# Graph attention on one core: VectorE reads one of two operands from PSUM, and ScalarE makes small copies

## The chip, the cores and the metric

The kernel runs on one core of a Trainium2 chip. The metric is the device time of the whole program in microseconds. Engines are called PE (TensorE), VectorE, ScalarE, GpSimd and SP (SyncE, which here only issues DMAs).

## What is computed

One graph attention layer behind a layer norm, over 6250 nodes with 256 features and 106,250 directed edges, sorted by their target `dst`:

```python
h = relu(layernorm(x))
z = h @ W.T
logits = z[src] @ a_src + z[dst] @ a_dst + edge_attr_64 @ a_e
e = leaky_relu(logits, 0.2)
m = segment_max(e, dst)
ex = exp(e - m[dst])
denom = segment_sum(ex, dst)
out = x + segment_sum((ex / denom[dst])[:, None] * z[src], dst)
```

## The kernel before, in words

**Node stage** (until about 61 us). It normalizes `x` and keeps for every node a row of 258 values: `h`, a 1 and `s` = `h` times W.T a_src. The rows go to a table in DRAM. Of the target side value `d` = `h` times W.T a_dst, PE makes the part for 20 of the 50 node tiles; the other 30 are the *late dots* (`late_d`, line 1138), which VectorE makes at the start of the edge stage, each a `tensor_tensor_reduce` of `hs` and `uv_bc[:, 1, :]`, 125x256, both in SBUF. `d` then goes through DRAM to be laid out by windows, is turned by PE, and is split into three bf16 parts, `d3`.

**Edge stage** (`sorted_path`). There are 49 windows of 128 nodes and 49 blocks of 17 chunks of 128 edges. Step k loads block k and sums window k - 1. Every engine runs its own queue over the steps, written out by hand in the order of the code: four steps, a loop that is unrolled four times, and the last steps. Waits are on semaphores.

- *GpSimd* gathers node rows for every edge: 17 indirect DMAs a step, 128 rows of 258 floats each (line 854), 831 in all, into a ring of four slots. It waits for `slot_free` and for `index`, which ScalarE writes two steps ahead.
- *SP* loads `ef` (edge features), `dst_bc` (targets as int16, copied over all partitions) and `dst_wide` (targets of a block as 17 rows of 256 int32, with 64 neighbours at either side) two steps ahead, once `prepared` says that VectorE has used the old ones.
- *ScalarE* in step k: `index` for k + 2 (L968); `agg` = the sums of window k - 2 divided by `den` (L996); the copy `aggT` of its transpose from PSUM (L999); `ex` = exp(`below`) (L1003); then `one_hots(k + 2)`: `apart` = |node number - target| (L981) and `is_dst` = relu(1 - `apart`) (L986), three instructions each.
- *PE* in step k: `sums` (L895), 34 weighted chunks of window k - 1 in five parts, with `agg`'s transposes (L920) and the product with W (L928) between them; `wide` (L912), which turns `r` so that a block's logits lie along 17 rows; the turn back of `top` (L950); `targets(k + 1)` (L881), which picks `d` of each edge's target with `is_dst`.
- *VectorE* in step k: `den` (L1068, L1070); `d_dst` and `rel` (L1073, L1075); `numbers(k + 2)` and `d_parts(k + 2)` (L1023, L1029), small copies of three node numbers and of three windows of `d3` for ScalarE and PE; `r` = gathered `s` + `ee` (L1083), which waits for the gathers of the step; two scans over the turned `r` that find the maximum of each target's edges (L1092, L1094), `top` (L1098), `both`, `leaky`, `below` (L1090 to L1108); 29 weight matrices `wts` (L1060); the output `o` (L1120); and `edge_terms(k + 1)`: `fall` = each target less its right neighbour (L1036), zero where the neighbours are the same node, `ef_a` (L1040), `cut` = `fall` times a big number (L1043), which the scans add, and `ee` (L1046).

The table of attention weights `ae` and the `iota` that the weights compare with already lie in PSUM (`held_ps`). `general_path` does not run with sorted targets.

The lines that the change touches are `fall` and its operand, the late dots, and the two small copies:

```python
nc.vector.tensor_tensor(fall[:], dst_wide[:, h, 0:WIDE - 1], dst_wide[:, h, 1:WIDE],
                        ALU.subtract).then_inc(fall_made, 1)
```

Of the kernel before, what the change touches and what calls it, by code (L numbers as in the profile page):

```python
# [614 lines left out]
def sorted_path(nc, g):  # L615
# [19 lines left out]
    WIDE = CH + 2 * HALO  # L635
# [17 lines left out]
    with ExitStack() as ctx:  # L653
# [43 lines left out]
        z_ps = ps("z_ps", [WN, F])  # L697
        aggT_ps = ps("aggT_ps", [128, KF, WN])
        d_ps = ps("d_ps", [CH, 2, 512])
# [28 lines left out]
        id_kept = sem("id_kept")  # L728
        d3_kept = sem("d3_kept")
        apart_made = sem("apart_made")  # L730
        is_dst_made = sem("is_dst_made")
        d_summed = sem("d_summed")
        d_kept = sem("d_kept")
        fall_made = sem("fall_made")
        scanned = sem("scanned")
# [13 lines left out]
        aggT_kept = sem("aggT_kept")  # L749
# [40 lines left out]
        with nc.Block() as block:  # L790
# [174 lines left out]
            def _(act):  # L965
                def indices(k):
# [5 lines left out]
                         (slice(GE + LEFT * CH, None), slice(GE - RIGHT * CH, GE), 2))  # L972

                def one_hots(k):

                    h = k.c % 2
                    act.wait_ge(loaded[h], loads_to(k))
                    wait(act, is_dst_made, k.times(3))
                    wait(act, id_kept, k.times(1, 1))
                    for to, of, w in views:  # L980
                        nc.scalar.activation(apart[:, to], dst_bc[0:WN, h, of], ACT.Abs, scale=-1.0,  # L981
                                             bias=id_now[:, h, w:w + 1]).then_inc(apart_made, 1)
                    wait(act, d_summed, k.times(1))
                    act.wait_ge(apart_made, k.times(3, 3))
                    for to, of, w in views:
                        nc.scalar.activation(is_dst[:, to], apart[:, to], ACT.Relu, scale=-1.0,  # L986
                                             bias=one_col[:]).then_inc(is_dst_made, 1)

                def one(k):
# [3 lines left out]
                    if has(k, -2, NW):  # L993
                        wait(act, den_made, k.times(2, -2))
                        wait(act, agg_turned, k.times(1, -2))
                        nc.scalar.mul(agg[:], acc[:, h, 0:F], den[:, 1:2]).then_inc(agg_made, 1)  # L996
                        wait(act, agg_turned, k.times(1, -1))
                        wait(act, z_made, k.times(1, -2))
                        nc.scalar.copy(aggT[:].rearrange("p k n -> p (k n)"),  # L999
                                       aggT_ps[:].rearrange("p k n -> p (k n)")).then_inc(aggT_kept, 1)  # L1000
                    if has(k, 0, NB):
                        wait(act, below_made, k.times(1, 1))
                        nc.scalar.activation(ex[:, h, :], below[:], ACT.Exp).then_inc(ex_made, 1)  # L1003
                    if has(k, 2, NB):
                        one_hots(k.plus(2))

                def body():
                    indices(Step(0))
                    indices(Step(1))
                    act.wait_ge(one_set, 1)  # L1010
                    one_hots(Step(0))
                    one_hots(Step(1))
                    steps(act, one)
# [4 lines left out]
            def _(dve):  # L1018
                def numbers(k):

                    h = k.c % 2
                    wait(dve, apart_made, k.times(3, -3))
                    nc.vector.tensor_copy(id_now[:, h], node_id[:, bass.ds(k.times(1), 3)]).then_inc(id_kept, 1)  # L1023

                def d_parts(k):

                    h = k.c % 2
                    wait(dve, d_summed, k.times(1, -1))
                    nc.vector.tensor_copy(d3_now[:, h], d3[:, bass.ds(k.times(1), 3), :]).then_inc(d3_kept, 1)  # L1029

                def edge_terms(k):
# [3 lines left out]
                    wait(dve, fall_made, k.times(2))  # L1035
                    nc.vector.tensor_tensor(fall[:], dst_wide[:, h, 0:WIDE - 1], dst_wide[:, h, 1:WIDE],  # L1036
                                            ALU.subtract).then_inc(fall_made, 1)
# [26 lines left out]
                def one(k):  # L1064
# [6 lines left out]
                    if has(k, 0, NB):  # L1071
# [3 lines left out]
                        nc.vector.tensor_copy(rel[:, h, :], rel_all[:, bass.ds(k.times(G), G)]).then_inc(rel_kept, 1)  # L1075
                    if has(k, 2, NB):
                        numbers(k.plus(2))
                        d_parts(k.plus(2))
                    if has(k, 0, NW):
# [44 lines left out]
                def body():  # L1124
# [7 lines left out]
                    dve.wait_ge(r_cleared, 1)  # L1132
                    numbers(Step(0))
                    numbers(Step(1))
                    for n, t in enumerate(late_d):
                        if n >= 2:
                            dve.wait_ge(d_made, n - 1)
                        nc.vector.tensor_tensor_reduce(product[:, n % 2, :], hs[:, t, 0:F], uv_bc[:, 1, :], 1.0, 0.0,
                                                       ALU.mult, ALU.add, d_all[:, t:t + 1]).then_inc(d_made, 1)
# [16 lines left out]
                    dve.wait_ge(split, 5)  # L1156
                    d_parts(Step(0))
                    d_parts(Step(1))
                    steps(dve, one)

# [270 lines left out]
```

## Time and profile before

| | |
|---|---|
| median of 3 runs | 1151.79 us (1149.98 to 1151.8) |
| profiled execution | 1150.6 us, its span 1148.8 us |
| busy of the span | PE 78%, VectorE 72%, GpSimd 72%, ScalarE 40% |
| mean share of the DMA engines' time, both big queues | 34.5% and 25.1% |
| weights L1060 on VectorE | 1407 of 399 ns |
| sums L895 on PE | 2814 of 423 ns |
| gathers L854 on GpSimd | 831 of 951 ns |

The span is the time between the first and the last instruction that the profiler saw; the execution's own time has 1.8 us around it. Busy shares say little here, since four engines take turns: what counts is which engine's wait ends last in a step.
### The profile page before, as it was taken

How to read it: one execution, taken by the hardware profiler on the slowest of the kernel's cores; microseconds unless marked ns; L12 is line 12 of the kernel's file. 1: busy time of each engine (PE TensorE's matmuls, PEld its weight loads, DVE VectorE, ACT ScalarE, POOL GpSimd, SP SyncE). 2: the span in 40 equal slices, each digit the busy share in tenths (PEclk: the TensorE clock that was granted, in tenths of full speed). 3: DMA queues.
4: the chain of work that ended last, by engine and by line, in shares of the span. 5: the costliest groups of instructions: out<-in, count | busy, mean ns of one | idle time of the engine just before them, and what ended most of it. 6: DMA issues, size and time to landing. Idle time of an engine off the chain costs nothing.

```text
span 1148.8 us, 16837 instructions
## 1 busy us (share of the span) xinstructions
PE 894.5 (78%) x4885; PEld 720.3 (63%) x4885; DVE 823.8 (72%) x2629; ACT 461.1 (40%) x575; POOL 821.4 (72%) x897
## 2 busy tenths in 40 slices
PE   4603788887888788788788788788888788788886
PEld 3602666666666666676667576666666567666665
DVE  6864577677686777686786786786776786876864
ACT  5635253353353443343443443433533533533500
POOL 1757777777777777777777777777777777777760
PEclk9556888988989989988989898889889898898898
DMA  9576555755656656656656556557556556566540
GB/s 251 182 222 190 151 155 158 199 155 160 195 154 175 182 154 180 177 154 175 180 156 194 159 153 190 167 159 196 156 160 195 154 160 196 153 170 188 151 110 17
DMA packets 174533, 193.43 MB, mean 168 GB/s; under 512 B 124212, under 2 KB 139634, under 8 KB 173873
## 3 DMA queue, kind: packets, MB, share of 16 engines
q0 software_dynamic: 39888, 109.82, 34.5%
q1 hardware_dynamic: 131938, 82.16, 25.1%
q10 hardware_dynamic: 2682, 1.15, 0.5%
q8 instruction: 11, 0.18, 0.1%
q14 instruction: 14, 0.11, 0.0%
HBM read 179.97 MB, written 13.52 MB: 168 GB/s over the span
## 4 chain that ended last, share of the span: by engine, by line
POOL 54%; issue 20%; PE 9%; DVE 9%; ACT 1%; DMA 0%; POOLq 0%; DVEq 0%; ACTq 0%
POOL gathered_rows L854 54%; PE acc L895 8%; DVE wts L1060 7%; PE z_ps L928 1%; DVE ef_a L1040 1%; DMA gathered_rows<-node_table,index 0%; PE aggT_ps L920 0%; ACT agg L996 0%; PE turn_bank L912 0%; DVE o L1120 0%; DVE fall L1036 0%; ACT ex L1003 0%; DVE leaky L1105 0%; DVE below L1108 0%; DVE both L1102 0%
## 5 line engine op out<-in xcount | busy, mean ns | idle before, releaser
L854 POOL DMA_INDIRECT gathered_rows<-node_table,index x831 | 790.6, 951 | 261.2 <-issue 252.5
L895 PE MATMUL acc<-gathered_rows,wts 128*128 128x257 f32 x2814 | 747.2, 423 | 139.9 <-DVE wts L1060 127.1
L895 PEld LDWEIGHTS acc<-gathered_rows,wts 128*128 128x128 f32 x2814 | 584.2, 214 | 257.6 <-DVE wts L1060 138.3
L1060 DVE TENSOR_SCALAR wts<-held_ps,rel,ex 128x128 f32<-128x128 f32 x1407 | 452.8, 399 | 14.0 <-ACT ex L1003 13.4
L981 ACT ACTIVATE apart<-dst_bc,id_now 128x2176 bf16<-128x2176 int16 x147 | 184.1, 1315 | 8.6 <-DMA dst_wide<-dst_pad 8.1
L986 ACT ACTIVATE is_dst<-apart,one_col 128x2176 bf16<-128x2176 bf16 x147 | 184.2, 1315 | 2.1
L1003 ACT ACTIVATE ex<-below 128x17 f32<-128x17 f32 x49 | 10.7, 218 | 330.0 <-DVE below L1108 326.3
L996 ACT ACTIVATE agg<-acc,den 128x256 f32<-128x256 f32 x49 | 23.2, 473 | 272.9 <-DVE den L1070 272.9
L1083 DVE TENSOR_TENSOR r<-gathered_rows,ee 128x17 f32<-128x17 f32 x49 | 9.0, 184 | 129.2 <-DMA gathered_rows<-node_table,index 129.0
L1092 DVE TENSOR_TENSOR_SCAN fwd<-cut,turn_bank 17x191 f32<-17x191 f32 x49 | 26.4, 539 | 73.3 <-PE turn_bank L912 73.3
L1040 DVE TENSOR_TENSOR ef_a<-ef,held_ps 128x1088 f32<-128x1088 f32 x49 | 62.1, 1268 | 0.0
L1046 DVE TENSOR_REDUCE ee<-ef_a 128x17 f32<-128x1088 f32 x49 | 62.0, 1265 | 0.0
L928 PE MATMUL z_ps<-WT,aggT 128*128 128x256 f32 x196 | 50.8, 382 | 0.5 <-ACT aggT L999 0.5
L1102 DVE TENSOR_TENSOR both<-turn_bank,d_dst 128x17 f32<-128x17 f32 x49 | 8.6, 176 | 52.4 <-PE turn_bank L950 52.4
L881 PE MATMUL d_ps<-d_now,is_dst 128*128 128x3 bf16 x1419 | 43.3, 165 | 1.6 <-DVE d_now L1029 1.6
L912 PE MATMUL turn_bank<-ident,r 128*17 128x128 f32 x147 | 24.9, 279 | 25.1 <-DVE r L1083 22.4
L920 PE MATMUL aggT_ps<-ident,agg 128*128 128x128 f32 x98 | 20.8, 294 | 28.1 <-ACT agg L996 28.0
L928 PEld LDWEIGHTS z_ps<-WT,aggT 128*128 128x128 f32 x196 | 38.3, 196 | 6.6 <-ACT aggT L999 0.7
L881 PEld LDWEIGHTS d_ps<-d_now,is_dst 128*128 128x128 bf16 x1419 | 38.9, 96 | 3.1 <-DVE d_now L1029 1.8
L920 PEld LDWEIGHTS aggT_ps<-ident,agg 128*128 128x128 f32 x98 | 10.8, 140 | 44.2 <-ACT agg L996 43.0
L912 PEld LDWEIGHTS turn_bank<-ident,r 128*17 128x17 f32 x147 | 13.0, 98 | 37.1 <-DVE r L1083 28.2
L999 ACT COPY aggT<-aggT_ps 128x256 f32<-128x256 f32 x49 | 18.2, 372 | 35.5 <-PE aggT_ps L920 35.5
(119 smaller groups left out, 419.4 us busy)
## 6 DMA issues: line engine op xcount, KB each, us to landing
dst_bc<-dst_pad SPq DMA_DIRECT2D x49, 544.0 KB
ef<-in_edge_attr SPq DMA_DIRECT2D x48, 544.0 KB
gathered_rows<-node_table,index POOLq DMA_INDIRECT x831
x_now<-in_x SPq DMA_DIRECT2D x48, 128.0 KB, 5.4
out<-o SPq DMA_DIRECT2D x48, 128.0 KB, 2.0
node_table<-gathered_rows SPq DMA_DIRECT2D x5, 1128.8 KB
x_all<-in_x SPq DMA_DIRECT2D x10, 560.0 KB
dst_wide<-dst_pad SPq DMA_DIRECT2D x49, 17.0 KB
```

Of the source, the lines that this page charges most:

```text
L854: pool.indirect_dma_start(out=rows[:, s, j, :], **on_row(table, index[:, s, j:j + 1])).then_inc(gathered[s], 16)
L881: mm = nc.tensor.matmul(d_ps[:, h, 3 * b:3 * b + 3], one_hot, d3_now[:, h, w, :], start=(n == 0), stop=(n == len(hot) - 1))
L895: mm = nc.tensor.matmul(acc[:, w.c % 2, 0:F + 1], wts[:, n, :], rows[0:CH, chunk // G % UNROLL, chunk % G, 0:F + 1], start=(n == first), s ...
L912: mm = nc.tensor.transpose(three_ps[:, CH * n:CH * n + CH], r[:, h, n:n + G], ident[0:CH, 0:CH])
L920: mm = nc.tensor.transpose(aggT_ps[:, c, :], agg[:, 128 * c:128 * c + 128], ident[0:WN, 0:WN])
L928: mm = nc.tensor.matmul(z_ps[:], aggT[:, c, :], WT[:, c, :], start=(c == 0), stop=(c == KF - 1))
L981: nc.scalar.activation(apart[:, to], dst_bc[0:WN, h, of], ACT.Abs, scale=-1.0, bias=id_now[:, h, w:w + 1]).then_inc(apart_made, 1)
L986: nc.scalar.activation(is_dst[:, to], apart[:, to], ACT.Relu, scale=-1.0, bias=one_col[:]).then_inc(is_dst_made, 1)
L1040: nc.vector.tensor_tensor(ef_a[:], ef[:, h], ae_ps.unsqueeze(1).broadcast_to([CH, G, FE]), ALU.mult).then_inc(ef_a_made, 1)
L1046: nc.vector.tensor_reduce(ee[:, h, :], ef_a[:], AX.X, ALU.add).then_inc(ee_made, 1)
L1060: ins = nc.vector.tensor_scalar(wts[:, n, :], iota_ps[:, at:at + WN], rel[:, h, b:b + 1], ex[:, h, b:b + 1], ALU.is_equal, ALU.mult)
L1092: nc.vector.tensor_tensor_scan(fwd[:, 1:HALO + CH], cut[:, h, 0:HALO + CH - 1], wide_ps[:, 1:HALO + CH], -BIG, ALU.add, ALU.max)
```

## The change

The copies of node numbers and of `d3` go from VectorE to ScalarE. ScalarE also copies `dst_wide` into the unused half of the PSUM bank of `aggT_ps` (`steps_ps`), converted to f32, and `fall` reads its left operand there in all steps but the first and the last. The late dots read `uv_bc[:, 1, :]` from a copy in the bank of `z_ps`, which is not in use yet.

```diff
-        aggT_ps = ps("aggT_ps", [128, KF, WN])
+        turned_bank = ps("turned_bank", [128, 512])
+        aggT_ps = turned_bank[:, 0:KF * WN].rearrange("p (k n) -> p k n", k=KF)
+        steps_ps = turned_bank[0:G, KF * WN:KF * WN + WIDE]
...
+                def d_parts(k):
+
+                    nc.scalar.copy(d3_now[:, k.c % 2], d3[:, bass.ds(k.times(1), 3), :]).then_inc(d3_kept, 1)
+
                 def one_hots(k):
 
                     h = k.c % 2
+                    nc.scalar.copy(id_now[:, h], node_id[:, bass.ds(k.times(1), 3)]).then_inc(id_kept, 1)
                     act.wait_ge(loaded[h], loads_to(k))
...
+                    if has(k, 2, NB):
+                        if not has(k, -2, NW):
+                            act.wait_ge(fall_made, 2 * k.c + 1)
+                        nc.scalar.copy(steps_ps, dst_wide[:, 1 - h]).then_inc(steps_kept, 1)
                     if has(k, 0, NB):
                         wait(act, below_made, k.times(1, 1))
                         nc.scalar.activation(ex[:, h, :], below[:], ACT.Exp).then_inc(ex_made, 1)
                     if has(k, 2, NB):
                         one_hots(k.plus(2))
+                        d_parts(k.plus(2))
 
                 def body():
                     indices(Step(0))
                     indices(Step(1))
                     act.wait_ge(one_set, 1)
                     one_hots(Step(0))
+                    act.wait_ge(d_split, 1)
+                    d_parts(Step(0))
+                    d_parts(Step(1))
                     one_hots(Step(1))
                     steps(act, one)
...
-                    nc.vector.tensor_tensor(fall[:], dst_wide[:, h, 0:WIDE - 1], dst_wide[:, h, 1:WIDE],
+                    in_psum = has(k, 1, NB) and (k.i is not None or k.c > 0)
+                    if in_psum:
+                        wait(dve, steps_kept, k.times(1))
+                    left = steps_ps[:, 0:WIDE - 1] if in_psum else dst_wide[:, h, 0:WIDE - 1]
+                    nc.vector.tensor_tensor(fall[:], left, dst_wide[:, h, 1:WIDE],
                                             ALU.subtract).then_inc(fall_made, 1)
...
-                    if has(k, 2, NB):
-                        numbers(k.plus(2))
-                        d_parts(k.plus(2))
...
-                    numbers(Step(0))
-                    numbers(Step(1))
+                    d_side = z_ps[0:PN, :]
+                    nc.vector.tensor_copy(d_side, uv_bc[:, 1, :]).then_inc(d_side_kept, 1)
+                    dve.wait_ge(d_side_kept, 1)
                     for n, t in enumerate(late_d):
                         if n >= 2:
                             dve.wait_ge(d_made, n - 1)
-                        nc.vector.tensor_tensor_reduce(product[:, n % 2, :], hs[:, t, 0:F], uv_bc[:, 1, :], 1.0, 0.0,
+                        nc.vector.tensor_tensor_reduce(product[:, n % 2, :], hs[:, t, 0:F], d_side, 1.0, 0.0,
                                                        ALU.mult, ALU.add, d_all[:, t:t + 1]).then_inc(d_made, 1)
...
-                    d_parts(Step(0))
-                    d_parts(Step(1))
+                    dve.sem_inc(d_split, 1)
                     steps(dve, one)
```

VectorE's queue from the output of one step to the `r` of the next. Before:

```order
L1120 TENSOR_TENSOR o<-z_ps,x_now 128x256
L1036 TENSOR_TENSOR fall<-dst_wide 17x255
L1040 TENSOR_TENSOR ef_a<-ef,held_ps 128x1088
L1043 TENSOR_SCALAR cut<-fall 17x255
L1046 TENSOR_REDUCE ee<-ef_a 128x17
L1068 TENSOR_SCALAR den<-acc 128x1
L1070 RECIPROCAL den<-den 128x1
L1073 TENSOR_REDUCE d_dst<-d_ps 128x17
L1075 COPY rel<-rel_all 128x17
L1023 COPY id_now<-node_id 128x3
L1029 COPY d_now<-d 128x9
L1083 TENSOR_TENSOR r<-gathered_rows,ee 128x17
```

and of the change, in the same place (lines are those of the changed kernel):

```order
L1127 TENSOR_TENSOR o<-z_ps,x_now 128x256
L1046 TENSOR_TENSOR fall<-turned_bank,dst_wide 17x255
L1050 TENSOR_TENSOR ef_a<-ef,held_ps 128x1088
L1053 TENSOR_SCALAR cut<-fall 17x255
L1056 TENSOR_REDUCE ee<-ef_a 128x17
L1078 TENSOR_SCALAR den<-acc 128x1
L1080 RECIPROCAL den<-den 128x1
L1083 TENSOR_REDUCE d_dst<-d_ps 128x17
L1085 COPY rel<-rel_all 128x17
L1090 TENSOR_TENSOR r<-gathered_rows,ee 128x17
```

`fall` has an operand in the PSUM bank, and the two copies between `rel` and `r` are gone. ScalarE's queue over one step, from `index`, of the change:

```order
L973 COPY index<-src_all 128x17
L1006 ACTIVATE agg<-acc,den 128x256
L1009 COPY aggT<-turned_bank 128x256
L1014 CAST turned_bank<-dst_wide 17x256
L1017 ACTIVATE ex<-below 128x17
L986 COPY id_now<-node_id 128x3
L991 ACTIVATE apart<-dst_bc,id_now 128x2176
L991 ACTIVATE apart<-dst_bc,id_now 128x896
L991 ACTIVATE apart<-dst_bc,id_now 128x640
L996 ACTIVATE is_dst<-apart,one_col 128x2176
L996 ACTIVATE is_dst<-apart,one_col 128x896
L996 ACTIVATE is_dst<-apart,one_col 128x640
```

Three rows are new in a step: the cast of `dst_wide` ahead of `ex`, the copy of node numbers behind it, and the copy of `d3` behind these rows, ahead of the next `index`. The queues of PE, SP and GpSimd hold the same instructions in the same order as before.

## Rows read from the trace of the kernel before

**Rows 1.** The page's chain that ended last, shares of the span by engine

```profile
POOL 54%; issue 20%; PE 9%; DVE 9%; ACT 1%; DMA 0%; POOLq 0%; DVEq 0%; ACTq 0%
```

**Rows 2.** Chain in order of time from 899 to 912 us: start, us, what

```profile
902.98 5.73 DMA gathered_rows<-node_table,index
```

**Rows 3.** Groups of GpSimd: line, engine, operation, count | busy us, mean ns | idle before

```profile
L854 POOL DMA_INDIRECT gathered_rows<-node_table,index x831 | 790.6, 951 | 261.2 <-issue 252.5 <-ACT index L968 8.4 <-DVEq L1141 0.3
```

**Rows 4.** All waits: us in total, times, longest

```profile
DVE r L1083 <- DMA gathered_rows<-node_table,index: 129.0, 44, 9.0
PE turn_bank L912 <- DVE r L1083: 22.4, 9, 8.6
PE turn_bank L912 <- DVE r L1086: 2.5, 4, 1.4
ACT ex L1003 <- DVE below L1108: 326.3, 48, 16.3
```

**Rows 5.** Timeline of PE, four windows: start, us, what [idle before <-releaser]

```profile
95.25 0.82 PE L912 MATMUL turn_bank<-ident,r 128*17 128x128 f32 x3 [5.82 <-DVE r L1083]
...
116.58 0.82 PE L912 MATMUL turn_bank<-ident,r 128*17 128x128 f32 x3 [8.60 <-DVE r L1083]
...
140.84 0.50 PE L912 MATMUL turn_bank<-ident,r 128*17 128x128 f32 x3 [1.36 <-DVE r L1083]
...
908.98 0.50 PE L912 MATMUL turn_bank<-ident,r 128*17 128x128 f32 x3 [1.63 <-DVE r L1083]
```

**Rows 6.** Timeline at the start: gathers beside the late dots

```profile
70.86 1.17 POOL L854 DMA_INDIRECT gathered_rows<-node_table,index  x1 [8.36 <-ACT index L968]
...
80.46 0.42 DVE L1138 CUSTOM_DVE_ANT_0 product<-gathered_rows,uv_bc 125x256 f32<-125x256 f32 x1
80.62 1.08 POOL L854 DMA_INDIRECT gathered_rows<-node_table,index  x1 [0.30 <-issue]
```

**Rows 7.** Timeline, gathers beside `fall` and `cut`, three windows

```profile
132.18 0.40 DVE L1036 TENSOR_TENSOR fall<-dst_wide 17x255 f32<-17x255 int32 x1
132.37 1.04 POOL L854 DMA_INDIRECT gathered_rows<-node_table,index  x1 [0.30 <-issue]
133.71 0.27 DVE L1043 TENSOR_SCALAR cut<-fall 17x255 f32<-17x255 f32 x1
133.71 1.09 POOL L854 DMA_INDIRECT gathered_rows<-node_table,index  x1 [0.30 <-issue]
...
559.58 0.40 DVE L1036 TENSOR_TENSOR fall<-dst_wide 17x255 f32<-17x255 int32 x1
559.63 1.18 POOL L854 DMA_INDIRECT gathered_rows<-node_table,index  x1 [0.30 <-issue]
...
857.58 1.06 POOL L854 DMA_INDIRECT gathered_rows<-node_table,index  x1 [0.30 <-issue]
```

**Rows 8.** Timeline, gathers that began before `fall` and before `top`

```profile
580.01 0.95 POOL L854 DMA_INDIRECT gathered_rows<-node_table,index  x1 [0.30 <-issue]
580.13 0.40 DVE L1036 TENSOR_TENSOR fall<-dst_wide 17x255 f32<-17x255 int32 x1
...
1100.83 0.94 POOL L854 DMA_INDIRECT gathered_rows<-node_table,index  x1 [0.30 <-issue]
1100.85 0.30 DVE L1098 TENSOR_TENSOR top<-fwd,bwd 17x128 f32<-17x128 f32 x1
```

**Rows 9.** Groups by form, VectorE and ScalarE

```profile
L1120 DVE TENSOR_TENSOR o<-z_ps,x_now 128x256 f32<-128x256 f32 x49 | 20.1, 410 | 9.2 <-PE z_ps L928 9.2
L1036 DVE TENSOR_TENSOR fall<-dst_wide 17x255 f32<-17x255 int32 x49 | 19.7, 402 | 0.4 <-ACT apart L981 0.4
L999 ACT COPY aggT<-aggT_ps 128x256 f32<-128x256 f32 x49 | 18.2, 372 | 35.5 <-PE aggT_ps L920 35.5
```

**Rows 10.** Timeline of ScalarE at the start

```profile
85.78 3.76 ACT L981 ACTIVATE apart<-dst_bc,id_now 128x2176 bf16<-128x2176 int16 x3
...
98.57 0.22 ACT L1003 ACTIVATE ex<-below 128x17 f32<-128x17 f32 x1 [3.78 <-issue]
```

More of the change, by code:

```diff
@@ L729, in sorted_path @@
         d3_kept = sem("d3_kept")
+        d_split = sem("d_split")
         apart_made = sem("apart_made")
@@ L733, in sorted_path @@
         d_kept = sem("d_kept")
+        steps_kept = sem("steps_kept")
+        d_side_kept = sem("d_side_kept")
         fall_made = sem("fall_made")
@@ L999, in one @@
                         nc.scalar.copy(aggT[:].rearrange("p k n -> p (k n)"),
-                                       aggT_ps[:].rearrange("p k n -> p (k n)")).then_inc(aggT_kept, 1)
+                                       turned_bank[:, 0:KF * WN]).then_inc(aggT_kept, 1)
+                    if has(k, 2, NB):
+                        if not has(k, -2, NW):
+                            act.wait_ge(fall_made, 2 * k.c + 1)
+                        nc.scalar.copy(steps_ps, dst_wide[:, 1 - h]).then_inc(steps_kept, 1)
                     if has(k, 0, NB):
@@ L1018, in _ @@
             def _(dve):
[L1019 to L1029, printed above, removed]
                 def edge_terms(k):
```

## The prediction

> **What bounds the kernel now.** I read the chain of waits first. Its shares [rows 1] put more than half of the span on GpSimd's gathers (line 854) and a fifth on "issue", the 0.30 us between two gathers: once the chain has reached GpSimd it never leaves it, back to the first gather at 70.86. The reader is to see that GpSimd waits for nobody: its idle time is all issue time [rows 3]. So from 70.86 on it runs 831 gathers, each of them 0.945 + 0.30 us unless something stretches it: 831 x 1.245 = 1035 us, 90% of the span. The chain in order of time [rows 2] shows where it leaves GpSimd: the last gather of window 38, issued at 902.98, lands at 908.71. From there to the end PE, VectorE and ScalarE hand the work to each other and no gather is waited for in a way that counts.
>
> The waits [rows 4] say how near the two are. VectorE waits for gathered rows 44 times, 129.0 us in all, but most of this is hidden behind PE. PE itself waits for `r` in 13 windows, 24.9 us. 5.82 and 8.60 of that are in the first two windows [rows 5], so only 10.5 us over the other 47. GpSimd is therefore the bound, by about 10 us in 1150, and the PE and VectorE loop is right behind. What GpSimd saves up to window 38 comes out of the time; what it saves after that does not.
>
> **What stretches a gather.** I laid VectorE's instructions beside the gathers. 38 of the 831 took over 0.96 us. The eight beside the late dots of `d` (line 1138, two operands in SBUF) took 1.17 (first) to 1.08 (last) [rows 6], 8.71 us together. 12 began while VectorE was in `fall` (line 1036): `fall` from 559.58 to 559.98 and a gather of 1.18 from 559.63, which ends 0.83 after `fall`; `fall` at 132.18 and a gather of 1.04 from 132.37, again 0.83 after; the last of them before window 38's end is the gather of 1.06 at 857.58 [rows 7]. 11 of the 12 are followed by a second one: since the next gather begins 1.13 us after `fall` ends, and so does `cut` (line 1043), both begin at the same hundredth, and that gather takes 1.09 (133.71 in [rows 7]). The order of starting decides: where the gather began first it took 0.95 although `fall` started 0.12 later, and the gather at 1100.83 took 0.94 with `top` starting 0.02 behind it, and `top` then took 0.30 [rows 8]. `ef_a`, `o` and the weights, with one operand in PSUM, run beside hundreds of gathers of 0.95; where one of them meets a long gather, a late dot, `fall`, `cut` or `top` is there too.
>
> **The change, part by part.**
> - Late dots read `uv_bc` from PSUM. By the pattern above they stop holding gathers up: 8.71 - 8 x 0.945 = **1.15 us** off GpSimd. For it VectorE writes a 125x256 copy into PSUM (by `o` of the same width some 0.41 us [rows 9]) and drops two small copies. Their own length should stay: 0.42 now [rows 6], and `o` has an operand in PSUM too. PE then waits 5.82 and 8.60 us for `r`, the gathers of the first two windows [rows 5], which hides any such shift.
> - `fall` reads one operand from PSUM. Before 903.9 there are 11 `fall` gathers (11.93 us, so 1.54 over the floor) and 10 `cut` gathers behind them (10.91 us, 1.46 over). The first go. For the second I must choose. Eight of the twelve `fall`s start some 0.20 before a gather; without the stretch `cut` starts 0.08 after the next gather, not with it. By [rows 8] the gather that started first is not held, so I count both: **3.0 us**. If `cut` still held it until its own end, those eight windows would give nothing. Only the four falls that start 0.04 to 0.06 before a gather would: 0.23 in step 0, and 3 x (0.23 + 0.15), together 1.4 us. Those are the ends of the range for this term. What is left (`cut` and `top` alone, 0.5 us) stays.
> - The length of `fall` itself: 0.402 mean now, `o` from PSUM 0.410 at 256 wide [rows 9]. Nothing.
> - ScalarE copies `dst_wide` into PSUM between `aggT` and `ex`: at most about `aggT`'s 0.37 us [rows 9], 48 times. It waits 326 us there for `below` [rows 4], 6 to 7 us in each window. Cover would have to shrink to 0.4 us before it costs anything.
> - The copies of node numbers and of `d` (40 + 9 each on VectorE, between `rel` and `r`) move behind `ex` on ScalarE, each shorter than `aggT`'s 0.37, since they hold 3 or 9 columns instead of 256. On VectorE they stood in front of a wait for gathered rows, so taking them away gives nothing; on ScalarE they push `apart`, `is_dst` and what follows them back by less than 0.8 us, ahead of the next `ex` with its wait of 6 to 7 us. Nothing. SP's and GpSimd's queues get and lose no instruction.
> - Start: ScalarE now waits for `d_split` before it makes the one-hots of step 1, so `apart` of step 1 (3.76 us, then from 85.78) no longer hides behind the way of `d` through DRAM. ScalarE was idle for 3.78 us before `ex` at 98.57 [rows 10]; the delay uses these up. A few tenths more would vanish in the 8.60 us before 116.58. Nothing.
>
> Sum: 1.15 + 3.0 = 4.15 us off GpSimd before window 38, and the loop behind it keeps up, since PE waited 1.63 us there for `r` [rows 5]. Against the profiled execution: 1150.6 - 4.15 = 1146.5. The median of the runs lies 1.2 above that execution, so I forecast a median of 1151.8 - 4.1 = **1147.7 us**, or -0.36%. About 0.2% (2.3 us) is what a measurement of this kernel can tell from no change; it is faster in that sense below 1149.5.
>
> The Trainium skill ("SBUF — State Buffer", section Who interferes with whom) says that a VectorE instruction with two SBUF inputs contends with a GpSimd instruction that reads SBUF, and that whichever starts first keeps the shared port pair for its whole length. The trace agrees with both: 1.18 beside `fall`, 0.95 where the gather was first. The same section infers that a `tensor_tensor` leaves descriptor generation alone, since that needs the write side. By that sentence the change would take nothing off the gathers and the time would stay 1151.8. The rows speak against it.
>
> **The rivals.**
> 1. *Half of it.* `cut` goes on holding the gather even when it starts 0.08 later. Then 1.15 + 1.4 = 2.5 us: 1149.3. For it: `cut`, with one input, does 255 elements in 0.27 us where `fall` needs 0.40 [rows 7], so it works in another way and may hold GpSimd in another. Against: `top`'s row. 13%.
> 2. *The gain is caught behind GpSimd.* The wait moves to the landing: the last gather of window 38 took 5.73 us to land [rows 2]; the loads of `ef` and `dst_bc` (544 KB each) are issued by SP in the same microseconds. If earlier gathers meet more of these loads, or if the loop becomes the bound in more windows, 0 to 2 us are left: about 1151. For it: only 10 us of slack over the loop. Against: the landing depends on where GpSimd stands to the loop, and both shift together. 20%.
> 3. *The two-operand reads don't hold the gathers;* their stretch has another cause, as the skill's inference would have it, and the change does not do what it says. No change: 1151.8. Against it stand 12 cases with the same 0.83 us after the end of `fall`. 6%.
> 4. *Slower.* `fall` becomes long with its operand in PSUM: a mixed int32 and f32 read is not in any row. It lies on VectorE's way from the last weight to `den`, which releases ScalarE's `agg` and with it PE, in each of 46 windows. The loop has 10.5 - 1.36 = 9.1 us of slack behind window 2 [rows 4, 5], and GpSimd's saving up to there (1.15, and 0.4 of the first falls) takes 1.6 off the start. So the kernel ends over 0.2% slower once `fall` is longer by (9.1 + 1.6 + 2.3) / 46 = 0.28 us. At 0.75 instead of 0.40 it would be 46 x 0.35 - 10.7 = 5.4 us later: 1157.2. Nothing near suggests it (`o` 0.41). 4%.
>
> **How the numbers follow.** The forecast, with 3 to 5 us off the median, has 57%. Faster by over 0.2%: the forecast and half of rival 1, 0.64. Within 0.2%: the other half, rival 2 and 3 and a little of 4: 0.31. Slower: 0.05. Where the falls land against the gathers is chance, and the three runs before spread over 1.8 us, so the forecast alone spans 1145.3 to 1149.3. To leave out no more than 2 in 10 the range takes in rival 2: **1145.2 to 1151.0**.
>
> **What would show it.** After the change no gather beside the late dots or `fall` takes over 0.96 us, some five beside `cut` or `top` alone do, and the gathers' mean falls from 951 to 946 ns. The last gather ends about 4 us earlier after the first. The `fall` group stays near 0.40. VectorE's wait for gathered rows shrinks a little and PE's wait for `r` too. I am wrong if gathers stay long beside `fall`, if `cut` takes its place as what holds them, if the landing at the place where the chain leaves GpSimd is over 6 us, or if `fall` takes over 0.5 us.

## The result, and the profile after

| | before | changed |
|---|---|---|
| median beside each other, 5 runs each | 1151.8 us | 1146.42 us (1144.87 to 1148.12) |
| ratio | 1 | 0.9942, 95% interval 0.9926 to 0.9958 |
| profiled execution, its span | 1150.6, 1148.8 | 1148.12, 1146.4 |
| gathers over 0.96 us | 38 | 7 |

The kernel is 0.6% faster, 6.7 us by the ratio and 5.4 us by the medians, where 4.1 us were forecast. The profiled execution of the changed kernel is the longest of its five, so the two profiles stand only 2.5 us apart. From the first gather to the end of the last the distance is 4.3 us (1043.4 and 1039.1); the first gather starts 2.0 us later, at 72.88. The gathers' group, which answers to [rows 3], and three of the waits, which answer to [rows 4] (from the page's groups and the waits of the changed kernel):

```profile
L859 POOL DMA_INDIRECT gathered_rows<-node_table,index x831 | 786.2, 946 | 261.2 <-issue 252.8 <-ACT index L973 8.4
```

```profile
DVE r L1090 <- DMA gathered_rows<-node_table,index: 158.1, 47, 7.9
PE turn_bank L917 <- DVE r L1090: 20.0, 13, 6.6
PE turn_bank L917 <- DVE r L1093: 2.7, 4, 1.0
```

The mean gather fell from 951 to 946 ns, as forecast. GpSimd still waits for nobody. VectorE's wait for gathered rows is 29 us longer where I had it shrink, but one profile of each kernel can't say this: over the seven profiles of before that this study has in the end it is 129 to 160 us, mean 145, and over four of the change 140 to 167, mean 158. That the copies are gone from the place in front of it fits the longer wait (169 us in `copies_only` below) and is not shown beyond that. What counts is PE's wait for `r` (both lines of it together), and that shrinks, as forecast: 24.9 to 22.7 us here, 29.6 to 23.4 on average over the same profiles.

The timeline of one window of the changed kernel, which answers to [rows 7]:

```profile
154.34 0.40 DVE L1046 TENSOR_TENSOR fall<-turned_bank,dst_wide 17x255 f32<-17x255 f32 x1
154.54 0.95 POOL L859 DMA_INDIRECT gathered_rows<-node_table,index  x1 [0.30 <-issue]
155.79 0.94 POOL L859 DMA_INDIRECT gathered_rows<-node_table,index  x1 [0.30 <-issue]
155.86 0.27 DVE L1053 TENSOR_SCALAR cut<-fall 17x255 f32<-17x255 f32 x1
```

`fall` starts 0.20 before a gather, as in the window at 132 us of before, and the gather takes 0.95 and not 1.04. The next one starts 0.07 before `cut` and takes 0.94 and not 1.09. In this profile 21 `fall`s start 0.02 to 0.22 before a gather and none of these gathers is over 0.95; 15 `cut`s start 0.05 to 0.18 after one, and none of these gathers is held. What is left is `cut` or `top` meeting a gather by itself, here `cut` 0.03 ahead of it:

```profile
410.74 0.27 DVE L1053 TENSOR_SCALAR cut<-fall 17x255 f32<-17x255 f32 x1
410.77 1.06 POOL L859 DMA_INDIRECT gathered_rows<-node_table,index  x1 [0.30 <-issue]
```

The start, which answers to [rows 6]:

```profile
72.88 1.17 POOL L859 DMA_INDIRECT gathered_rows<-node_table,index  x1 [8.38 <-ACT index L973]
73.00 0.43 DVE L1141 COPY z_ps<-uv_bc 125x256 f32<-125x256 f32 x1
...
74.15 0.42 DVE L1146 CUSTOM_DVE_ANT_0 product<-gathered_rows,z_ps 125x256 f32<-125x256 f32 x1
74.36 0.95 POOL L859 DMA_INDIRECT gathered_rows<-node_table,index  x1 [0.30 <-issue]
```

Beside the late dots every gather but the first takes 0.95. The first takes 1.17 in every profile of this study, with the old late dots and without them. Groups by form of the moved and added work, and the chain where it leaves GpSimd:

```profile
L1046 DVE TENSOR_TENSOR fall<-turned_bank,dst_wide 17x255 f32<-17x255 f32 x47 | 18.8, 401 | 0.0
L1014 ACT CAST turned_bank<-dst_wide 17x256 f32<-17x256 int32 x47 | 17.0, 361 | 0.0
L981 ACT COPY d_now<-d 128x9 bf16 x40 | 7.4, 186 | 0.0
L986 ACT COPY id_now<-node_id 128x3 f32 x40 | 7.1, 177 | 0.0
```

```profile
922.14 5.42 DMA gathered_rows<-node_table,index
```

`fall` is as long as before (401 and 402 ns), the late dots too (0.42), and the chain leaves GpSimd one window later, after a landing of 5.42 us where it was 5.73. Where it leaves is chance too: between 903 and 1075 us in the profiles of before, between 922 and 1071 in those of the change.

### The profile page after: what moved, and what is told of

It reads as the page before. It is cut to its first block, busy times and chain, and to the rows that moved or that the text cites. A ratio compares the mean times of both kernels' runs of the same rounds, so it can differ in the third digit from the quotient of the medians.

```text
span 1146.4 us, 16886 instructions
## 1 busy us (share of the span) xinstructions
PE 893.1 (78%) x4885; PEld 718.4 (63%) x4885; DVE 813.1 (71%) x2532; ACT 484.6 (42%) x720; POOL 817.8 (71%) x897
## 3 DMA queue, kind: packets, MB, share of 16 engines
q0 software_dynamic: 39888, 109.82, 35.2%
q10 hardware_dynamic: 2682, 1.15, 0.5%
## 4 chain that ended last, share of the span: by engine, by line
POOL 55%; issue 21%; DVE 8%; PE 7%; ACT 1%; DMA 0%; POOLq 0%; DVEq 0%; ACTq 0%
POOL gathered_rows L859 55%; DVE wts L1070 6%; PE acc L900 6%; PE z_ps L933 1%; DMA gathered_rows<-node_table,index 0%; DVE ef_a L1050 0%; PE turned_bank L925 0%; ACT agg L1006 0%; PE turn_bank L917 0%; DVE o L1127 0%; DVE fall L1046 0%; ACT ex L1017 0%; DVE leaky L1112 0%; DVE below L1115 0%; POOLq L857 0%
## 5 line engine op out<-in xcount | busy, mean ns | idle before, releaser
L859 POOL DMA_INDIRECT gathered_rows<-node_table,index x831 | 786.2, 946 | 261.2 <-issue 252.8
L917 PE MATMUL turn_bank<-ident,r 128*17 128x128 f32 x147 | 24.9, 279 | 22.9 <-DVE r L1090 20.0
L925 PE MATMUL turned_bank<-ident,agg 128*128 128x128 f32 x98 | 21.0, 296 | 27.6 <-ACT agg L1006 27.6
L925 PEld LDWEIGHTS turned_bank<-ident,agg 128*128 128x128 f32 x98 | 10.4, 140 | 44.9 <-ACT agg L1006 44.0
L917 PEld LDWEIGHTS turn_bank<-ident,r 128*17 128x17 f32 x147 | 12.8, 98 | 35.3 <-DVE r L1090 26.4
L426 ACT ACTIVATE gathered_rows<-x_all,shift,rstd 125x256 f32<-125x256 f32 x50 | 27.2, 595 | 14.4 <-DVE shift L573 14.4
```

The lines of the kernel that those rows point to most:

```text
L426: nc.scalar.activation(hs[:, NT * k.c + j, 0:F], x_all[:, bass.ds(k.times(NT, j), 1), :] .rearrange("p a f -> p (a f)"), ACT.Relu, bias=sh ...
L859: pool.indirect_dma_start(out=rows[:, s, j, :], **on_row(table, index[:, s, j:j + 1])).then_inc(gathered[s], 16)
L917: mm = nc.tensor.transpose(three_ps[:, CH * n:CH * n + CH], r[:, h, n:n + G], ident[0:CH, 0:CH])
L925: mm = nc.tensor.transpose(aggT_ps[:, c, :], agg[:, 128 * c:128 * c + 128], ident[0:WN, 0:WN])
```

## The experiments

**One part at a time.** Each is measured beside before. `copies_only` has the copies on ScalarE and both reads from SBUF; `late_only` is before with

```diff
+                    d_side = z_ps[0:PN, :]
+                    nc.vector.tensor_copy(d_side, uv_bc[:, 1, :]).then_inc(d_side_kept, 1)
+                    dve.wait_ge(d_side_kept, 1)
...
-                        nc.vector.tensor_tensor_reduce(product[:, n % 2, :], hs[:, t, 0:F], uv_bc[:, 1, :], 1.0, 0.0,
+                        nc.vector.tensor_tensor_reduce(product[:, n % 2, :], hs[:, t, 0:F], d_side, 1.0, 0.0,
```

and `fall_only` is before with `steps_ps`, ScalarE's cast into it and

```diff
-                    nc.vector.tensor_tensor(fall[:], dst_wide[:, h, 0:WIDE - 1], dst_wide[:, h, 1:WIDE],
+                    left = steps_ps[:, 0:WIDE - 1] if in_psum else dst_wide[:, h, 0:WIDE - 1]
+                    nc.vector.tensor_tensor(fall[:], left, dst_wide[:, h, 1:WIDE],
```

`before_again` is the kernel before, unchanged.

> The kernel before once more, against itself: a ratio of 1.000 within its interval. What it is for is its second profile. The first profile of before had 38 gathers over 0.96 us and 5.3 us of stretch in all (790.6 us less 831 x 0.945). Theory A, that which gathers are held is chance in each execution and that the first profile was a lucky one: 6 to 9 us of stretch here, the surplus beside fall and cut, and the execution is later than 1150.6 by as much. Theory B, that the collisions repeat alike and the change gained its surplus of some 2 us by something else: 5 to 6 us of stretch again, at the same phases.

> Only the copies of node numbers and of d3 on ScalarE; fall and the late dots as before. Theory A: they stood in front of a wait for gathered rows and hold no gather, so 0 to -0.5 us, ratio 0.9995 to 1.000. Theory B (the surplus of the change comes from VectorE's shorter queue between rel and r, or from their getting out of GpSimd's way): -1.5 to -2.5 us, ratio 0.998 to 0.9987.

> Only the late dots with an operand in PSUM. Theory A: the gathers beside them take 0.945 again, except the first, beside the two id_now copies: about -1.0 us, ratio 0.999. Theory B: the same. A theory C, that two-operand reads don't hold gathers: ratio 1.000 and the eight gathers stay at 1.08.

> Only fall with its left operand in PSUM (with ScalarE's cast of dst_wide). Theory A: all stretch by fall and by the cut behind it goes, which in a typical execution is 5 us and more: -4.5 to -6 us, ratio 0.995 to 0.996. Theory B: the 3.0 us of the first profile, ratio 0.9974. If cut takes fall's place as what holds the gather: -1.4 us, ratio 0.9988.

| | ratio, 95% interval | gathers, busy us |
|---|---|---|
| before_again | 1.0006 (0.9991 to 1.0020) | 790.6 |
| copies_only | 1.0013 (1.0000 to 1.0026) | 790.7 |
| late_only | 0.9993 (0.9980 to 1.0006) | 791.1 |
| fall_only | 0.9974 (0.9960 to 0.9989) | 787.6 |

`fall_only` measured 3.0 us by the ratio, the forecast's own term, and 2.1 us by the medians; its interval is 1.3 to 4.6 us, so the time alone does not rule out the 1.4 us of the forecast's lower end. Its profile, groups of GpSimd:

```profile
L857 POOL DMA_INDIRECT gathered_rows<-node_table,index x831 | 787.6, 948 | 261.2 <-issue 252.5 <-ACT index L971 8.4 <-DVEq L1152 0.3
```

The copies gain nothing: theory B, that they brought the surplus, falls. The late dots' part is too small for its interval; its gathers' busy time does not show it either (791.1 us), since `fall` and `cut` held more of them in that profile (45 gathers over 0.96 us in all). The sum of `fall` and the late dots is some 3.8 us, 2.3 us with the 1.5 us by which `copies_only` came out slower; the whole measured more, but with intervals of 1.5 to 1.7 us to either side of each part that is not shown to be a real difference. `before_again` had 39 long gathers and 790.6 us, the same as the first profile, against theory A's 6 to 9 us of stretch; the later profiles of before come nearer to it.

**The price of a held gather.** Into the changed kernel goes one scratch operation a step, in front of VectorE's wait for gathered rows; `dose_psum` has `ae_ps` in place of `dose_a`.

```diff
+                        nc.vector.tensor_tensor(dose_o[:], dose_a[:].unsqueeze(1).broadcast_to([CH, 16, FE]), dose_b[:], ALU.add).then_inc(dosed, 1)
                         s = k.c % UNROLL
                         dve.wait_ge(gathered[s], 16 * G * k.turns(UNROLL, UNROLL) - (0 if has(k, 1, NW) else 16 * (G - IN_LAST)))
```

> The changed kernel with one scratch operation of VectorE a step, 128x1024, both operands in SBUF, put in front of the wait for gathered rows, where VectorE idles for some 3 us. If a two-operand read from SBUF holds each gather that starts inside it, one of 1.2 us holds one of about 0.9 of the gathers per step for 0.5 us on average: 0.4 to 0.5 us a step, 20 to 24 us in 48 steps, all of it in the time (ratio to before 1.013 to 1.018). If a tensor_tensor leaves descriptor generation alone: no long gathers, and the time of dose_psum.

> The same scratch operation with one operand in PSUM (broadcast from held_ps as ef_a has it). It takes the same 1.2 us of VectorE's idle time, so both theories say: no gather over 0.96 beside it, and 0 to 1 us over the change (ratio to before 0.996 to 0.997). If it is slower by more, VectorE's idle time in front of r is not free and the comparison with dose_sbuf has to be made against this kernel.

`dose_sbuf` measured 1168.7 us (ratio 1.0122, 1.0102 to 1.0143), `dose_psum` 1147.47 (0.9955, 0.9938 to 0.9972). VectorE's groups and GpSimd's gathers of `dose_sbuf`, one hit from its timeline, and then the same groups of `dose_psum`:

```profile
L1091 DVE TENSOR_TENSOR dose_o<-dose_a,dose_b 128x1024 f32<-128x1024 f32 x49 | 59.7, 1217 | 0.0
L863 POOL DMA_INDIRECT gathered_rows<-node_table,index x831 | 807.5, 972 | 261.2 <-issue 252.9 <-ACT index L977 8.4
...
549.55 1.22 DVE L1091 TENSOR_TENSOR dose_o<-dose_a,dose_b 128x1024 f32<-128x1024 f32 x1
549.71 1.88 POOL L863 DMA_INDIRECT gathered_rows<-node_table,index  x1 [0.30 <-issue]
```

```profile
L1091 DVE TENSOR_TENSOR dose_o<-held_ps,dose_b 128x1024 f32<-128x1024 f32 x49 | 59.6, 1216 | 0.0
L863 POOL DMA_INDIRECT gathered_rows<-node_table,index x831 | 786.6, 947 | 261.2 <-issue 252.9 <-ACT index L977 8.4
```

The operations are equally long, and only the one with both operands in SBUF holds gathers: 807.5 - 786.6 = 20.9 us of them, and the time differs by 1168.7 - 1147.5 = 21.2 us by the medians, 19 us by the ratios, with four executions of each. So a microsecond of held gathers costs about a microsecond, and 1.2 us a step of VectorE's time in that place costs nothing that shows (`after_again`, measured beside it, has 1147.52). The gather at 549.71 ends 0.82 us after the operation does, the same distance as behind `fall`. The Trainium skill ("SBUF — State Buffer", section Who interferes with whom) infers that a `tensor_tensor` does not disturb descriptor generation; these rows show that it does when both inputs are in SBUF, and they fit its other sentence, that such an instruction contends with a GpSimd instruction that reads SBUF.

All profiles of this study together say when a gather is held. 174 gathers begin while VectorE is in a `fall` with both operands in SBUF: 126 are held, and 47 of the other 48 begin in its last 0.13 us, as this one of before does (`fall` ends at 900.45):

```profile
900.05 0.40 DVE L1036 TENSOR_TENSOR fall<-dst_wide 17x255 f32<-17x255 int32 x1
900.33 0.95 POOL L854 DMA_INDIRECT gathered_rows<-node_table,index  x1 [0.30 <-issue]
```

214 begin while it is in a `fall` with one operand in PSUM, and none takes over 0.96 us. `below` and `r`, which also read two operands from SBUF but take only 0.18 us, hold no gather of the 66 that begin alone in their first 0.05 us.

**The whole against its parts.** `after_again` and `after_third` are the changed kernel. `fall_and_late` leaves the small copies on VectorE, and `fall_and_copies` leaves the late dots' operand in SBUF:

```diff
-                        nc.vector.tensor_tensor_reduce(product[:, n % 2, :], hs[:, t, 0:F], d_side, 1.0, 0.0,
+                        nc.vector.tensor_tensor_reduce(product[:, n % 2, :], hs[:, t, 0:F], uv_bc[:, 1, :], 1.0, 0.0,
```

> The change once more. So far the ratio is 0.9942 from five runs a side, while its two parts alone gave 0.9974 and 0.9993, and copies_only 1.0013. Theory A (the parts add up, and the first ratio was off by the spread of five runs, 1149.98 to 1155.18 on the side of before): 0.9960 to 0.9970, -3.5 to -4.6 us, and GpSimd's time from first to last gather 1039.1 us again where before has 1043.5. Theory B (the parts together give more than their sum, since one takes the cover off the other): 0.994 again.

> The change, measured beside the two kernels that leave one part of it out. GpSimd's time from the first gather to the last was 1039.1 in both profiles of it, against 1043.5 in both of before: 4.4 us. The ratios were 0.9942 and 0.9951, 1 to 2 us more than that. If the surplus is real: 0.994 to 0.9955 again, and the loop's part (end of the span less the end of the last gather) is shorter than in before. If it is spread: 0.9955 to 0.9965.

> The change without its third part: node numbers and d3 stay on VectorE. Theory A (only gathers count): as after_third, within 0.5 us. Theory D (the copies hold gathers or the loop once the rest is gone): 1 to 2 us slower than after_third, and gathers over 0.96 us beside id_now or d_now in the trace.

> The change without the late dots' part. Theory A: 1.0 us slower than after_third, GpSimd's time 1040.2. If the late dots cost more than the stretch of their eight gathers, 2 us or more slower.

| | median, us | ratio, 95% interval | gathers, busy us |
|---|---|---|---|
| after_again | 1147.52 | 0.9951 (0.9937 to 0.9965) | 786.2 |
| after_third | 1146.54 | 0.9933 (0.9917 to 0.9949) | 786.6 |
| fall_and_late | 1147.87 | 0.9944 (0.9927 to 0.9961) | 786.2 |
| fall_and_copies | 1148.01 | 0.9950 (0.9931 to 0.9969) | 787.9 |

The last three stood side by side. Without the copies' move 1.3 us are missing by the medians, without the late dots' part 1.5 us, both within the intervals. No gather beside `id_now` or `d_now` is long in `fall_and_late`, but for the program's first. `fall_and_copies` gives up 1.3 us of gathers against `after_third`. The changed kernel stands at 1146.4 to 1147.5 in its three measurements so far; it is before whose median went from 1151.0 to 1153.0 and 1154.95.

**Where before spends its longer executions.** The kernel before again, unchanged, in four profiles.

> The kernel before, four profiles of it one after the other (this is the first), each read in three pieces: the start of the first gather, the time from there to the end of the last gather, and the rest to the end of the span. The two profiles so far are of fast draws: 70.9 + 1043.4 + 34.5 and 69.3 + 1043.5 + 35.2, while the runs reach 1156. Theory E (the loop behind the gathers gives the surplus): in the slower executions the first piece is 69 to 73 and the second 1043.5 again, and the third is 37 to 39. Theory F (the stretch itself varies): the second piece is 1045 to 1048 where the time is over 1153.

> The second of four profiles of the kernel before, with the two theories of before_3: a third piece of 37 to 39 us in a slow execution (E), or a second piece of 1045 to 1048 (F).

> The third of four profiles of the kernel before, with the two theories of before_3: a third piece of 37 to 39 us in a slow execution (E), or a second piece of 1045 to 1048 (F).

> The fourth of four profiles of the kernel before, with the two theories of before_3: a third piece of 37 to 39 us in a slow execution (E), or a second piece of 1045 to 1048 (F).

| | its time, us | first gather | first to last gather | rest |
|---|---|---|---|---|
| before, the first profile | 1150.6 | 70.86 | 1043.42 | 34.5 |
| before_again | 1149.78 | 69.28 | 1043.52 | 35.2 |
| before_3 | 1151.90 | 70.24 | 1043.96 | 35.9 |
| before_4 | 1151.98 | 71.15 | 1044.46 | 34.7 |
| before_5 | 1150.89 | 70.01 | 1044.52 | 34.7 |
| before_6 | 1152.46 | 71.51 | 1043.94 | 35.3 |
| changed, the first profile | 1148.12 | 72.88 | 1039.08 | 34.4 |
| after_again | 1147.31 | 70.87 | 1039.06 | 35.7 |
| after_third | 1146.77 | 69.38 | 1039.45 | 36.2 |

No draw over 1153 us was among the four, so the question stays open at this point. The table still says something: the second piece moves from 1043.4 to 1044.5, and the two profiles that had been read were the lowest. `before_3` to `before_6` have 46 or 47 gathers over 0.96 us where the first profile had 38. GpSimd's group in one of them:

```profile
L854 POOL DMA_INDIRECT gathered_rows<-node_table,index x831 | 791.7, 953 | 261.2 <-issue 252.5 <-ACT index L968 8.4 <-DVEq L1141 0.3
```

That is `before_5`. The first piece scatters from one execution to the next, by 2.2 us in before and 3.5 us in the change. The two longest profiles but that of `dose_sbuf`, `copies_only` (1154.13) and `late_only` (1155.18), have 1043.5 and 1044.0 in the second piece, but 37.5 and 37.7 in the third. In `late_only` the chain leaves GpSimd with this:

```profile
1032.07 6.38 DMA gathered_rows<-node_table,index
```

A landing of 6.38 us, with PE waiting 2.28 us for `r` behind it. So what theory E said of before is seen in these two relatives of it, and in none of the six profiles of before itself. Both still have `fall` in SBUF, but `fall_and_late`, which has not, comes near them with 36.7; whether longer rests come with held gathers, or by chance, these profiles can't say.

**The same code against itself, and a shorter way.** `before_7` is before, `after_fourth` is the changed kernel, and `cut_on_act_2` and `cut_on_act` are the changed kernel with `cut` made by ScalarE ahead of `agg`:

```diff
-                    dve.wait_ge(fall_made, k.times(2, 1))
-                    nc.vector.tensor_scalar(cut[:, h, :], fall[:], BIG, None, ALU.mult).then_inc(fall_made, 1)
...
+                    if has(k, 0, NB):
+                        act.wait_ge(fall_made, k.times(2, 1))
+                        nc.scalar.mul(cut[:, h, :], fall[:], BIG).then_inc(fall_made, 1)
```

> The change with cut made by ScalarE, in its idle time ahead of agg; the scans wait for it instead. It takes the last cut stretches off the gathers (3 of them, 0.25 us) and 0.20 us a step off VectorE's way from the last weight to den. If the loop of PE and VectorE is the bound behind the last window in which GpSimd's gathers are waited for (10 windows): -2 us against the change, ratio to before 0.994 to 0.995. If the gathers bound those windows too: -0.3 us, ratio 0.996 to 0.9965.

> Before against itself in one job with the change. Six profiles of before now give 1043.4 to 1044.5 us from the first gather to the end of the last (mean 1044.0), three of the change 1039.1 to 1039.5 (mean 1039.2): 4.8 us. If this is all there is: before_7 1.000 against before, and after_fourth 4.8 us under before_7. If before's runs scatter above their profiles for another reason, before_7 differs from before by 1 us or more although they are the same code.

> The change a fourth time. Gathers alone: -4.8 us against before_7, ratio 0.9958. With the surplus of the earlier jobs: 0.993 to 0.995, against before and before_7 alike.

> ScalarE makes cut, a second time. It measured 0.9947 beside 0.9951 of the change. If the shorter way from the last weight to den counts behind the last waited-for gather: 1 us or more under after_fourth. If not: within 0.5 us of it.

| | median, us | ratio, 95% interval | gathers, busy us |
|---|---|---|---|
| before_7 | 1153.62 | 1.0015 (1.0002 to 1.0028) | 792.6 |
| after_fourth | 1147.61 | 0.9963 (0.9949 to 0.9976) | 787.5 |
| cut_on_act | 1147.20 | 0.9947 (0.9935 to 0.9959) | 785.9 |
| cut_on_act_2 | 1147.10 | 0.9965 (0.9952 to 0.9979) | 786.0 |

`before_7` differs from `before`, the same code, by 1.7 us, outside its own interval. Against `before` the change is worth 4.3 us here, against `before_7` 6.0. So differences of 1 to 2 us lie within the scatter of before, which these intervals do not hold, and the surplus of the earlier ratios may be nothing else. The two profiles, read in the three pieces:

| | its time, us | first gather | first to last gather | rest |
|---|---|---|---|---|
| before_7 | 1153.56 | 70.86 | 1045.56 | 35.4 |
| after_fourth | 1148.50 | 71.31 | 1040.47 | 35.0 |

`before_7` is the draw over 1153 us that was missing above, and it shows what theory F said: 1045.56 us in the second piece and an ordinary third one. Some 1.0 us of it is no collision, for in both of these profiles the gathers that nothing holds take 946.7 ns where those of the first two profiles take 945.4; why is open. Over all profiles the third piece is no longer in before (35.1 us on average) than in the change (35.3), so what the loop adds behind the gathers does not tell the two kernels apart.

The gathers' busy time, 791.3 us on average over seven profiles of before and 786.6 over four of the change, gives 4.7 us (4.4 us between the first two, 5.1 us between `before_7` and `after_fourth`). The profiled executions themselves average 1151.6 and 1147.7 us, 3.9 us apart; in those of the change the first gather starts 0.5 us later. `cut_on_act` stands 0.3 and 0.5 us under the change beside it: the gathers that `cut` held are gone (two over 0.96 us are left in its first profile, the first gather and one beside `top`), and the shorter way to `den` shows no gain of its own. It has the lowest median each time it was measured, but by less than can be told from nothing.

## Why the prediction was right and where it was off

- *GpSimd is the bound, and each microsecond off its gathers comes out of the time.* Right, and the doses show it: 20.9 us of gathers, 21.2 us of time (19 by the ratios).
- *Two operands in SBUF hold a gather that starts inside, one in PSUM does not.* Right, for the late dots, for `fall` and for the scratch operation, but for the last 0.13 us of such an instruction: in the first profile 15 gathers began in `fall`, not 12, and the three that began in its last 0.13 us were not held.
- *Whoever starts first is not held, so the `cut` gathers go too.* This was the choice between 1.4 and 3.0 us. The 15 `cut`s that start just behind a gather leave it alone, and so rival 1 falls; the 3.0 us of `fall_only` fit, though the time alone would allow 1.4. The order holds but for some hundredths: `cut` held gathers that it started up to 0.02 us behind, and 18 gathers that began up to 0.04 us behind the start of `top` were not held. The prediction's "the trace agrees with both" went too far in one respect: a gather that starts first does not make `fall` wait for its whole length, for `fall`, with either operand, takes 0.40 us in the median wherever in a gather it begins. `cut` is held only in part of a gather: it takes up to 0.48 us in place of 0.27 where it starts 0.5 to 0.8 us behind a gather's start, and 0.27 where it starts earlier.
- *Late dots, 1.15 us.* Too large by 0.22: the first gather takes 1.17 without them too. The other seven gave what was forecast, 0.9 us by the rows; the time of `late_only`, 0.8 +- 1.5 us, can't show it.
- *The length of `fall`, the cast, the copies, the start: nothing.* Right as far as can be told: 401 ns; `copies_only` was 1.5 us slower and `fall_and_late` 1.3 us slower than the whole change, opposite signs, both within the 1.7 us by which before differs from itself; the cast of 0.36 us lies in a wait of 291 us; `ex` of step 0 came 28.7 us after the first gather instead of 27.7, and PE still waited 6.6 us behind it. Rival 4 falls with the first of these, rival 3 with the doses. Rival 2, the gain caught at a landing, did not happen: the chain left GpSimd after landings of 5.3 to 5.8 us in the four profiles of the change, and the gain came out in the time. In `late_only` a landing of 6.38 us did cost something.
- *4.1 us.* **This is the step that was off: the 3.0 us for `fall` and `cut`.** The mechanism was right; its size was taken from one execution, "11 `fall` gathers (11.93 us) and 10 `cut` gathers (10.91 us)", as if these were fixed counts. They are draws: six more profiles of before had 39 to 47 stretched gathers where the first had 38. Over all seven, and four of the change, `fall` and `cut` give 3.8 us and the late dots 0.9, together 4.7 us instead of 4.1. (The forecast itself comes to 4.4 when the gathers after window 38 are counted too; in most profiles the chain leaves GpSimd later than that window.)
- *The median of before, 1151.8.* That was the middle of three. All 108 timed executions of before in this study average 1152.5, from 1148.4 to 1157.1; 23 of the change average 1147.1, from 1144.9 to 1149.2. The difference is 5.4 us, 0.47%. The forecast of 1147.7 for the changed kernel lies 0.6 from its average; the distance was wrong by twice that, since the three runs of before stood low by 0.7. The range's lower end, 1145.2, left no room for a gain of more than 6.6 us, and the first ratio shows 6.7. That this one ratio lies 1.3 us above the 5.4 is the scatter of five executions on either side, and the 5.4 lie inside what the range allows.
- *The chances.* They do not add up as written: half of rival 1 and rivals 2 and 3 make 0.325 for no change, where 0.31 stands, and rival 4 was given 4% where 0.05 stands for slower.
- *Open.* 5.4 us less the 4.7 of the gathers leaves 0.7 us, and no profile shows where it lies. The scatter of before is wider (standard deviation 2.0 us against 1.2), and two of its relatives show some of it behind the last waited-for gather, `before_7` ahead of it. That held gathers cause it was not shown.

## What to carry to other kernels

Where GpSimd issues gathers without a pause and is the bound, look at each VectorE instruction of 0.2 us or more that has both inputs in SBUF, or is a `tensor_scalar` between SBUF tiles like `cut`, and that can be in flight when a gather begins; here one operand in an idle piece of PSUM took it out of the way at no cost in length. The copies of 0.17 us held no gather. Count such meetings over several profiles, since where they fall is chance, and one profile gave 38 where others gave 47. And before a surplus of 0.1 to 0.2% is explained, run the old kernel against itself: here it differed by 0.15% from its own code, with an interval that did not hold 1.

## What the runs showed that I had not expected

- A held operation pulls the next one in: behind a gather stretched by `fall`, the next gather and `cut` start within 0.01 us of each other, and `cut` holds it again (1.09 us), in 11 of 12 cases in the first profile. Half of `fall`'s price was paid under another line's name.
- The first of the 831 gathers takes 1.17 us in all twenty profiles, whatever stands beside it (late dots from SBUF, from PSUM, or a memset), the others 0.945. Why is open.
- VectorE pays too: a copy of three columns (`id_now`) takes up to 0.42 us where it starts 0.5 to 0.6 us behind a gather's start, and 0.17 in most other places. That time lay off the path here.
- A `tensor_tensor` of 1.22 us can hold a gather for nearly its whole length: 1.88 us instead of 0.95.
